# A three-layer feature-crossing kernel: high passes first, one adding DMA for both sums, a later 32-row subtraction, and one group moved from VectorE to GpSimd

## The chip, the core and the metric

The kernel runs on one NeuronCore of a Trainium2 chip. The metric is device time in microseconds (us). Before the change it is 568.38 us, the median of three runs (567.72 to 569.48). Engine names: PE is TensorE's matmul side, PEld its weight loads, DVE is VectorE, ACT is ScalarE, POOL is GpSimd, and SP is SyncE, which here only issues DMAs.

## What is computed

The reference is a compressed interaction network over `x` of 512 x 39 x 16 float32 values. Each of three layers multiplies every one of 39 fields with every row of the state `h` of the layer before, and contracts the products with weights to 128 rows. The first 64 rows of the first two layers are the next state; the other 64, and all 128 of the third, are the output, summed over the 16 values of `d`.

```python
for i, (W, b) in enumerate(zip(Ws, bs)):
    Wr = W.reshape(F0, Fk, L)
    z = jnp.einsum('bfd,bgd->bfgd', x, h)
    cur = jax.nn.relu(jnp.einsum('bfgd,fgl->bld', z, Wr) + b[None, :, None])
    if i != n - 1:
        h = cur[:, :L // 2]
        direct = cur[:, L // 2:]
    else:
        direct = cur
    outs.append(direct)
return jnp.concatenate(outs, axis=1).sum(-1)
```

The sizes are B = 512, F = 39, D = 16, L = 128.

## The kernel before, in words

The 16 values of `d` are 16 iterations. In each, the products of a layer are tiles of 128 rows by 512 columns: 7 for the first layer (called layer 0), 20 for each of the other two. They are made and consumed in groups of two tiles, 24 groups to an iteration, in the order that the table `STEPS` sets. This text numbers the groups of an iteration from 0 to 23, as `STEPS` does: 0 to 9 are layer 1, 10 to 13 the last four of layer 2 for the value of `d` before, 14 to 17 layer 0 for the value after, and 18 to 23 the first six of layer 2.

A tile is multiplied with its weights in one of two ways. A native tile is one float32 matmul (it shows as two records, `acc<-z,wn`). A split tile is cut into a high part `zh`, which ACT makes by rounding (`round_products`), and a low part `zl = z - zh`; it takes three passes of a faster format: `zh` with the high weights `wh`, `zh` with the low weights `wl`, and `zl` with `wh`. Tile 19 of layers 1 and 2 takes two passes, and the last tile of layer 0 takes one, since its low part is put into other rows of `zh` by a subtraction over 32 rows (`split`, where `s == C_LAST`, group 17).

So a group passes through four engines, each of which works through the groups in order:

- DVE multiplies (`make`, L383). For a group whose low part DVE makes itself, the product goes to `zv` in PSUM, otherwise to `z` in SBUF, a ring of 12 groups.
- ACT rounds to `zh` (`round_products`, L470), a ring of 8 groups.
- DVE (`split`, L396 and L393) or POOL (`split_products`, L591) subtracts. Which one is in `MIX`: `VV` is two tiles split by DVE, `PP` two by POOL, `PN` one split by POOL and one native, `V1` the single one of group 17. Per iteration POOL has 7 groups of two tiles and 11 of one; DVE has groups 0, 4, 10, 14 and 20 of two, and group 17. DVE does a `split` right behind the next group's `make`.
- PE runs the passes (`group`, L691): the native tile first, then tile by tile its three passes. Ahead of a group's first split pass stands one wait, for the low part.

Besides, ACT reads the accumulators out. `relu_out(0)` stands ahead of the rounding of group 22 and needs group 17 of PE: two activations to `h_in` (L480) and one to `direct01` (L484). `relu_out(1)` stands ahead of group 16 and needs group 9; `relu_last` (L491) behind the rounding of group 19 needs group 13. POOL adds what they leave to the sums: `add_first` (L605) behind group 1 and `add_last` (L598) behind group 21, each over 128 x 512.

Of the kernel before, what the change touches and what calls it, by code (L numbers as in the profile page):

```python
# [27 lines left out]
P = 128  # L28
# [20 lines left out]
       1: [VV, PN, PP, PN, VV, PN, PP, PN, PN, PS],  # L49
# [13 lines left out]
STEADY = 1  # L63
assert len(STEPS) % RING == 0 == len(STEPS) % HIGHS
# [131 lines left out]
def cin_kernel(nc, x3_rows, xr_rows, x_rows, w0a, w0b, w1, w1n, w2, w2n, b, ident_dram, out):  # L196
    with ExitStack() as ctx:
# [50 lines left out]
        added01, added2 = sem("added01"), sem("added2")  # L248
# [104 lines left out]
        def _(dve):  # L353
# [58 lines left out]
            dve.memset(sum01[:], 0.0).then_inc(cleared, 1)  # L412
            dve.memset(sum2[:], 0.0).then_inc(cleared, 1)
# [18 lines left out]
            dve.wait_ge(added01, D)  # L432
# [3 lines left out]
            dve.wait_ge(added2, D - 1)  # L436
            dve.scalar_tensor_tensor(sum2[:], acc[2][:], less[:, 2:3], sum2[:], ALU.max, ALU.add).then_inc(added2, 1)
            dve.wait_ge(added2, D)
# [11 lines left out]
        def _(act):  # L450
# [102 lines left out]
        def _(pool):  # L553
# [40 lines left out]
            def add_last(i):  # L594

                pool.wait_ge(acc_read[2], i)
                pool.wait_ge(added2, i)
                pool.tensor_tensor(sum2[:], sum2[:], direct2[:], ALU.add).then_inc(added2, 1)  # L598

            def add_first(i):  # L600

                pool.wait_ge(acc_read[1], i + 1)
                pool.wait_ge(acc_read[0], i + 2)
                pool.wait_ge(added01, i + 1)
                pool.tensor_tensor(sum01[:], sum01[:], direct01[:], ALU.add).then_inc(added01, 1)  # L605
# [14 lines left out]
            pool.wait_ge(cleared, 2)  # L620
# [7 lines left out]
            with pool.Fori(0, (D - 4) // 2) as pair:  # L628
# [9 lines left out]
        def _(pe):  # L638
            def group(i, s):
# [25 lines left out]
                order = [*range(v + p, n), *range(v + p)]  # L665
                for k in order:
                    if k == v + p:
                        pe.wait_ge(z_made, groups_over(i, s))
                    elif k == 0 and v:
                        pe.wait_ge(vect_split, vect_over(i, s))  # L670
                    elif k == 0:
                        pe.wait_ge(pool_split, pool_over(i, s))
                    t = GROUP * g + k
                    d = P
                    if from_stage(i, s):
                        d = Q if (layer, t) == (0, 6) else H if layer and t == HALF else P
                        terms = [(stage[0:d, stage_at(layer, t), :], z[0:d, slot, k, :])]
                    elif k >= v + p:
                        terms = [(wn[0:d, NATIVE[layer, t], :], z[0:d, slot, k, :])]
                    else:  # L680
                        at = SPLIT[layer, t]
                        hi, lo = zh[0:d, zh_at(i, s) + k, :], zl[0:d, slot, k, :]
                        if (layer, t) == (0, 6):
                            terms = [(wh[:, at, :], zh[:, zh_at(i, s) + k, :])]
                        elif layer and t == HALF:

                            terms = [(wh[:, at, :], hi), (wh[:, at, :], lo)]
                        else:
                            terms = [(wh[0:d, at, :], hi), (wl[0:d, at, :], hi), (wh[0:d, at, :], lo)]
                    for m, (w, zz) in enumerate(terms):  # L690
                        mm = pe.matmul(into[:], w, zz, start=first and k == order[0] and m == 0,  # L691
                                       stop=last and k == order[-1] and m == len(terms) - 1)
# [28 lines left out]
            pe.wait_ge(added01, D + 1)  # L721
# [3 lines left out]
            for n in range(2):  # L725
                pe.wait_ge(added2, D + 1 + n)
# [51 lines left out]
```

## Time and profile before

| what | value |
|---|---|
| median of three runs | 568.38 us |
| the profiled execution, device time | 568.63 us |
| span of its profile | 566.8 us |
| PE busy | 559.3 us (99%) |
| DVE busy | 534.3 us (94%) |
| POOL busy | 515.3 us (91%) |
| ACT busy | 388.8 us (69%) |
| granted clock of TensorE | 1.00 in all of the span |

The span is what the profiler saw between the first and the last instruction; the device time has 1.8 us more around it. A matmul's recorded end is modelled, and records overlap, so PE's pace is read from the distance between two starts and not from its busy share. The same goes for the small overlaps between records of the other engines: two neighbours' starts lie 0.05 to 0.1 us closer than the first one's duration.

### The profile page before, as it was taken

To read this page: it belongs to the slowest core of one execution; us is meant where nothing else is said; L and a number is where in the kernel's file an instruction comes from. 1 tells how busy PE (TensorE), PEld (TensorE's weight loads), DVE (VectorE), ACT (ScalarE), POOL (GpSimd) and SP (SyncE) were. 2 spreads that over 40 slices of the span, in tenths; PEclk is the share of its full clock that TensorE was granted. 3 is DMA by queue.
4 is the path that set the end of the run, shared out by engine and by line. 5 is a ranking of instruction groups with operands and counts; after the bars stand their busy time and mean duration, and the time that the engine had idled before them with its cause. 6 is when DMAs were issued, how large, how long until landed. Compare 5 with 4: busy or idle time off the path is not lost.

```text
span 566.8 us, 7638 instructions
## 1 busy us (share of the span) xinstructions
PE 559.3 (99%) x2013; PEld 374.8 (66%) x2013; DVE 534.3 (94%) x484; ACT 388.8 (69%) x517; POOL 515.3 (91%) x336
## 2 busy tenths in 40 slices
PE   8999999999999999999999999999999999999997
PEld 3445666767667676676766677676776766666665
DVE  4679999999999999999999999999999999999984
ACT  2364776967769676776967768586776967667562
POOL 2287999999999999999999999999999999999984
PEclk9999999999999999999999999999999999999999
DMA  8995991936739185581937639184672918540001
GB/s 329 424 413 218 423 417 57 341 145 256 262 102 348 68 324 194 199 317 69 324 127 274 244 138 356 35 346 161 226 292 80 364 75 286 215 149 0 1 2 37
DMA packets 21104, 122.41 MB, mean 216 GB/s; under 512 B 2401, under 2 KB 3553, under 8 KB 8929
## 3 DMA queue, kind: packets, MB, share of 16 engines
q1 hardware_dynamic: 21088, 122.24, 57.1%
q8 instruction: 6, 0.10, 0.1%
q14 instruction: 10, 0.07, 0.0%
HBM read 121.70 MB, written 0.52 MB: 216 GB/s over the span
## 4 chain that ended last, share of the span: by engine, by line
PE 85%; DMA 5%; POOL 3%; issue 3%; ACT 2%; DVE 1%; SPq 0%; POOLq 0%; ACTq 0%; DVEq 0%
PE acc L691 85%; DMA xr<-in_xr_rows 5%; POOL zl L591 2%; POOL wl L578 1%; DVE z L383 1%; ACT zh L470 1%; ACT h_in L480 0%; POOL sum L605 0%; DVE zv L383 0%; ACT direct L484 0%; DVE sum L442 0%; ACT x3p L498 0%; POOL wh L572 0%; PE acc L729 0%; SPq L314 0%
## 5 line engine op out<-in xcount | busy, mean ns | idle before, releaser
L591 POOL TENSOR_TENSOR zl<-z,zh 128x512 fp32r<-128x512 f32 (+1 forms) x273 | 461.1, 1724 | 21.8 <-ACT zh L470 21.7
L383 DVE TENSOR_TENSOR z<-xb,h_in 128x1024 f32<-128x1024 f32 x259 | 306.0, 1214 | 12.0 <-issue 5.5
L470 ACT ACTIVATE zh<-z 128x512 fp32r<-128x512 f32 (+1 forms) x273 | 216.1, 797 | 109.6 <-DVE z L383 95.5
L691 PE MATMUL acc<-zh,wh 128*128 128x512 f32 x546 | 283.3, 523 | 1.5 <-POOL zl L591 1.0
L691 PE MATMUL acc<-zl,wh 128*128 128x512 f32 x531 | 209.0, 394 | 0.0
L691 PE MATMUL acc<-zh,wl 128*128 128x512 f32 x500 | 196.7, 393 | 0.0
L691 PE MATMUL acc<-z,wn 128*128 128x512 f32 x334 | 170.3, 591 | 0.0
L691 PEld LDWEIGHTS acc<-zh,wh 128*128 128x128 f32 x546 | 102.6, 188 | 70.0 <-issue 39.8
L691 PEld LDWEIGHTS acc<-zh,wl 128*128 128x128 f32 x500 | 94.1, 188 | 53.5 <-issue 40.6
L691 PEld LDWEIGHTS acc<-zl,wh 128*128 128x128 f32 x531 | 99.6, 188 | 23.0
L470 ACT ACTIVATE zh<-zv 128x1024 fp32r<-128x1024 f32 (+1 forms) x91 | 87.0, 956 | 38.9 <-DVE zv L383 36.7
L396 DVE TENSOR_TENSOR zl<-zv,zh 128x1024 fp32r<-128x1024 f32 x76 | 93.1, 1225 | 0.5
L383 DVE TENSOR_TENSOR zv<-xb,h_in 128x1024 f32<-128x1024 f32 x61 | 74.6, 1223 | 0.0
L691 PEld LDWEIGHTS acc<-z,wn 128*128 128x128 f32 x334 | 62.7, 188 | 13.9
L383 DVE TENSOR_TENSOR z<-xr,x3p 128x1024 f32<-128x1024 f32 (+1 forms) x34 | 40.6, 1198 | 3.9 <-DMA xr<-in_xr_rows 3.8
L480 ACT ACTIVATE h_in<-acc,bias 64x512 f32<-64x512 f32 x62 | 40.1, 646 | 1.7 <-PE acc L691 0.5
L691 PE MATMUL acc<-z,xb 128*128 128x512 f32 (+2 forms) x78 | 35.1, 600 | 1.2 <-DVE xb L418 1.0
L578 POOL TENSOR_TENSOR wl<-xb,wh 128x128 fp32r<-128x128 f32 (+1 forms) x23 | 12.5, 572 | 21.7 <-ACT wh L458 21.5
L383 DVE TENSOR_TENSOR zv<-xr,x3p 128x1024 f32<-128x1024 f32 (+1 forms) x30 | 28.7, 956 | 0.1
L691 PEld LDWEIGHTS acc<-z,xb 128*128 128x128 f32 (+2 forms) x78 | 14.2, 189 | 21.5 <-issue 19.7
L484 ACT ACTIVATE direct<-acc,bias 64x512 f32<-64x512 f32 x30 | 20.5, 684 | 0.7
L605 POOL TENSOR_TENSOR sum<-sum,direct 128x512 f32<-128x512 f32 x15 | 19.5, 1303 | 0.0
(36 smaller groups left out, 84.4 us busy)
## 6 DMA issues: line engine op xcount, KB each, us to landing
xb<-in_x_rows SPq DMA_DIRECT2D x80, 1024.0 KB, 6.1
xr<-in_xr_rows SPq DMA_DIRECT2D x15, 1024.0 KB, 5.4
xr<-in_xr_rows SPq DMA_DIRECT2D x16, 768.0 KB, 4.6
x<-in_x_rows SPq DMA_DIRECT2D x16, 256.0 KB, 3.2
xb<-in_w SPq DMA_DIRECT2D x2, 768.0 KB, 12.5
xr<-in_xr_rows SPq DMA_DIRECT2D x2, 512.0 KB, 5.2
xb<-in_w SPq DMA_DIRECT2D x2, 512.0 KB, 10.4
xb<-in_w0a SPq DMA_DIRECT2D x1, 448.0 KB, 4.6
```

The lines of the kernel that those rows point to most:

```text
L383: dve.tensor_tensor(to, xs[0:rw, t0:t0 + n, :], h[layer][0:rw, :].unsqueeze(1).to_broadcast([rw, n, B]), ALU.mult).then_inc(z_made, 1)
L396: dve.tensor_tensor(zl[0:rw, slot, :, :], zv[0:rw, :, :], zh[0:rw, zh_at(i, s):zh_at(i, s) + 2, :].bitcast(F32), ALU.subtract).then_inc(ve ...
L470: act.activation(zh[0:rw, zh_at(i, s):zh_at(i, s) + k, :], src, ACT.Copy).then_inc(zh_ready, 1)
L480: act.activation(h[layer + 1][half * H:(half + 1) * H, :], acc[layer][0:H, :], ACT.Relu, bias=bias[0:H, layer:layer + 1]).then_inc(h_ready ...
L484: act.activation(direct, acc[layer][H:L, :], ACT.Relu, bias=bias[H:L, layer:layer + 1]).then_inc(acc_read[layer], 1)
L578: pool.tensor_tensor(wl[:, at:at + many, :], stage[:, s0:s0 + many, :], wh[:, at:at + many, :].bitcast(F32), ALU.subtract).then_inc(w_spli ...
L591: pool.tensor_tensor(zl[0:rw, slot, 0:p, :], z[0:rw, slot, 0:p, :], hi.bitcast(F32), ALU.subtract).then_inc(pool_split, 1)
L605: pool.tensor_tensor(sum01[:], sum01[:], direct01[:], ALU.add).then_inc(added01, 1)
L691: mm = pe.matmul(into[:], w, zz, start=first and k == order[0] and m == 0, stop=last and k == order[-1] and m == len(terms) - 1)
```

## The change

Four edits are made together.

1. The passes of a group are ordered by kind: native first, then all high ones (`zh` with `wh` and with `wl`), then the low ones (`zl` with `wh`). The high ones wait for ACT's rounding (`zh_ready`), and the low ones alone for the subtraction.
2. Group 4 changes from `VV` to `PP`: its low part of two tiles is made by POOL instead of DVE.
3. The 32-row subtraction of group 17 on DVE stands behind the product of group 19 instead of 18.
4. `add_first` and `add_last` are gone. `direct01` and `direct2` are halves of one buffer, the two sums of another, and behind group 1 POOL issues one DMA that adds 128 x 1024 values onto the sums in memory. The first two iterations of POOL stand outside its loop.

```diff
-       1: [VV, PN, PP, PN, VV, PN, PP, PN, PN, PS],
+       1: [VV, PN, PP, PN, PP, PN, PP, PN, PN, PS],
...
-        direct01 = sb("direct01", [P, B], F32)
-        direct2 = sb("direct2", [P, B], F32)
-        sum01 = sb("sum01", [P, B], F32)
-        sum2 = sb("sum2", [P, B], F32)
+        direct = sb("direct", [P, 2, B], F32)
+        sums = sb("sums", [P, 2, B], F32)
+        direct01, direct2, sum01, sum2 = direct[:, 0, :], direct[:, 1, :], sums[:, 0, :], sums[:, 1, :]
...
-                waiting = None
+                split_after = {}
                 for s in steps_of(i):
                     make(i, s, par)
-                    if waiting is not None:
-                        split(i, waiting)
-                    waiting = s if mix(i, s)[0] else None
-                if waiting is not None:
-                    split(i, waiting)
+                    if mix(i, s)[0]:
+                        split_after[s + (2 if s == C_LAST else 1)] = s
+                    if s in split_after:
+                        split(i, split_after.pop(s))
+                for s in split_after.values():
+                    split(i, s)
...
-                if layer == 1:
-                    act.wait_ge(added01, i + 1)
+                if layer == 1 and not (isinstance(i, int) and i < 1):
+                    act.wait_ge(summed, 16 * i)
...
-                act.wait_ge(added2, i)
+                act.wait_ge(summed, 16 * i)
...
-            def add_last(i):
...
-            def add_first(i):
...
             def iteration(i):
                 number = isinstance(i, int)
                 for s in steps_of(i):
+                    due = s == 1 and not (number and i < 1)
+                    if due:
+                        pool.wait_ge(acc_read[0], i + 1)
+                        pool.wait_ge(acc_read[1], i)
+                        if number and i == 1:
+                            pool.wait_ge(added01, 1)
+                            pool.wait_ge(added2, 1)
+                        else:
+                            pool.wait_ge(acc_read[2], i - 1)
+                            pool.wait_ge(summed, 16 * (i - 1))
                     split_products(i, s)
-                    if s == 1 and not (number and i < 1):
-                        add_first(i - 1)
-                    if s == B_LAST + LAG[2] + 1 and not (number and (i < 1 or i == D - 1)):
-                        add_last(i)
+                    if due:
+                        pool.dma_start(sums[:], direct[:], accum_op=ALU.add).then_inc(summed, 16)
...
+                        parts += [(HIGH, wh[:, at, :], hi), (LOW, wh[:, at, :], lo)]
+                        if not (layer and t == HALF):
+                            parts += [(HIGH, wl[:, at, :], hi)]
+                parts.sort(key=lambda part: part[0])
+                for m, (kind, w, zz) in enumerate(parts):
+                    if m == 0 or kind != parts[m - 1][0]:
+                        if kind == WHOLE:
+                            pe.wait_ge(z_made, groups_over(i, s))
+                        elif kind == HIGH:
+                            pe.wait_ge(zh_ready, rounded_over(i, s))
+                        elif v:
+                            pe.wait_ge(vect_split, vect_over(i, s))
                         else:
+                            pe.wait_ge(pool_split, pool_over(i, s))
+                    mm = pe.matmul(into[:], w, zz, start=first and m == 0, stop=last and m == len(parts) - 1)
```

What stands on POOL from group 1 on, in the iteration behind the loop. First the kernel before; a subtraction of one tile is `128x512`, of two `128x1024`:

```order
L591 TENSOR_TENSOR zl<-z,zh 128x512
L605 TENSOR_TENSOR sum<-sum,direct 128x512
L591 TENSOR_TENSOR zl<-z,zh 128x1024
L591 TENSOR_TENSOR zl<-z,zh 128x512 x2
L591 TENSOR_TENSOR zl<-z,zh 128x1024
```

The changed kernel, the same place (groups 1 to 6):

```order
L590 TENSOR_TENSOR zl<-z,zh 128x512
L608 DMA sums<-direct 128x1024
L590 TENSOR_TENSOR zl<-z,zh 128x1024
L590 TENSOR_TENSOR zl<-z,zh 128x512
L590 TENSOR_TENSOR zl<-z,zh 128x1024
L590 TENSOR_TENSOR zl<-z,zh 128x512
L590 TENSOR_TENSOR zl<-z,zh 128x1024
```

Between groups 1 and 6 the addition has become the issue of a DMA, and a subtraction over two tiles (group 4) has come in.

The five passes of group 8 on PE in the loop, with what each waits for. Before:

```order
L691 MATMUL acc<-zh,wh 128x512 [waits pool_split]
L691 MATMUL acc<-zh,wl 128x512
L691 MATMUL acc<-zl,wh 128x512
L691 MATMUL acc<-zh,wh 128x512
L691 MATMUL acc<-zl,wh 128x512
```

After:

```order
L688 MATMUL acc<-zh,wh 128x512 [waits zh_ready]
L688 MATMUL acc<-zh,wl 128x512
L688 MATMUL acc<-zh,wh 128x512
L687 REGISTER_ALU
L688 MATMUL acc<-zl,wh 128x512 [waits pool_split]
L688 MATMUL acc<-zl,wh 128x512
```

The wait for POOL has moved behind three passes; in a group of two full tiles it moves behind four, in a group with one split tile behind two.

## Rows read from the trace of the kernel before

**Rows 1.** The page: busy time of each engine, share of the span, instructions.

```profile
PE 559.3 (99%) x2013; PEld 374.8 (66%) x2013; DVE 534.3 (94%) x484; ACT 388.8 (69%) x517; POOL 515.3 (91%) x336
```

**Rows 2.** Busy time by stretch: start and end, length, engines, clock, DMA share, GB/s.

```profile
274.00:308.00 34.00, 34.00 (x127) 23.52 (x126) 33.55 (x31) 25.11 (x33) 32.95 (x21) 1.00 0.58 216
```

**Rows 3.** Waits by engine and line: us in total, times, longest.

```profile
PEld acc L691 <- POOL zl L591: 15.1, 47, 0.7
DVE zh L393 <- ACT zh L470: 5.7, 14, 0.4
```

**Rows 4.** Timeline of ACT (start, duration): group 17's copy, twice.

```profile
275.37 0.60 ACT L498 ACTIVATE x3p<-x 128x512 f32<-128x512 f32 x1
...
309.16 0.60 ACT L498 ACTIVATE x3p<-x 128x512 f32<-128x512 f32 x1
```

**Rows 5.** Timeline of PE: group 17; groups 1 and 2; group 8's fourth pass; group 17.

```profile
279.68 0.61 PE L691 MATMUL acc<-zh,wh 128*128 128x512 f32 x2
...
291.31 0.40 PE L691 MATMUL acc<-zh,wl 128*128 128x512 f32 x1
291.54 0.40 PE L691 MATMUL acc<-zl,wh 128*128 128x512 f32 x1
291.88 0.50 PE L691 MATMUL acc<-zh,wh 128*128 128x512 f32 x1
292.22 0.40 PE L691 MATMUL acc<-zh,wl 128*128 128x512 f32 x1
...
301.51 0.39 PE L691 MATMUL acc<-zh,wh 128*128 128x512 f32 x1
...
313.48 0.62 PE L691 MATMUL acc<-zh,wh 128*128 128x512 f32 x2
```

**Rows 6.** Timeline of ACT: `relu_out(0)`'s first two, then the roundings of groups 22 and 23.

```profile
280.15 1.31 ACT L480 ACTIVATE h_in<-acc,bias 64x512 f32<-64x512 f32 x2
282.19 1.58 ACT L470 ACTIVATE zh<-z 128x1024 fp32r<-128x1024 f32 x2
```

**Rows 7.** Timeline of POOL: groups 22, 23, 1; `add_first`; 2, 3, 5; then 6, 8.

```profile
283.33 4.88 POOL L591 TENSOR_TENSOR zl<-z,zh 128x1024 fp32r<-128x1024 f32 x3
288.15 1.32 POOL L605 TENSOR_TENSOR sum<-sum,direct 128x512 f32<-128x512 f32 x1
289.41 4.91 POOL L591 TENSOR_TENSOR zl<-z,zh 128x1024 fp32r<-128x1024 f32 x3
294.49 2.41 POOL L591 TENSOR_TENSOR zl<-z,zh 128x1024 fp32r<-128x1024 f32 x1 [0.17 <-ACT zh L470]
...
298.11 2.39 POOL L591 TENSOR_TENSOR zl<-z,zh 128x1024 fp32r<-128x1024 f32 x1
```

**Rows 8.** Groups by form, 104 to 444 us: busy, mean ns, idle before.

```profile
L591 POOL TENSOR_TENSOR zl<-z,zh 128x1024 fp32r<-128x1024 f32 x71 | 170.2, 2404 | 9.7 <-ACT zh L470 9.7
L591 POOL TENSOR_TENSOR zl<-z,zh 128x512 fp32r<-128x512 f32 x111 | 141.4, 1295 | 0.0
L396 DVE TENSOR_TENSOR zl<-zv,zh 128x1024 fp32r<-128x1024 f32 x50 | 61.2, 1225 | 0.0
```

**Rows 9.** A DMA's issue in SP's timeline; DMA issues by line, us to landing.

```profile
203.50 0.33 SPq L269 DMA_DIRECT2D xr<-in_xr_rows  x1
...
xr<-in_xr_rows SPq DMA_DIRECT2D x16, 768.0 KB, 4.6
```

**Rows 10.** Timeline of the first steady iteration: POOL groups 2 on and 6 on; PE group 8.

```profile
52.26 4.88 POOL L591 TENSOR_TENSOR zl<-z,zh 128x1024 fp32r<-128x1024 f32 x3 [0.23 <-ACT zh L470]
57.98 12.10 POOL L591 TENSOR_TENSOR zl<-z,zh 128x1024 fp32r<-128x1024 f32 x7 [0.84 <-ACT zh L470]
...
64.03 0.50 PE L691 MATMUL acc<-zh,wh 128*128 128x512 f32 x1 [0.21 <-POOL zl L591]
```

**Rows 11.** Timeline of PE near the end: group 18 of the last iteration.

```profile
546.18 0.40 PE L691 MATMUL acc<-zl,wh 128*128 128x512 f32 x1
547.36 0.47 PE L691 MATMUL acc<-zh,wh 128*128 128x512 f32 x1 [0.78 <-POOL zl L591]
```

More of the change, by code:

```diff
@@ L63 @@
 STEADY = 1
+WHOLE, HIGH, LOW = range(3)
 assert len(STEPS) % RING == 0 == len(STEPS) % HIGHS
@@ L246, in cin_kernel @@
         acc_read = {n: sem(f"acc{n}_read") for n in (0, 1, 2)}
-        added01, added2 = sem("added01"), sem("added2")
+        added01, added2, summed = sem("added01"), sem("added2"), sem("summed")
         blank_ready, cleared, less_ready = sem("blank_ready"), sem("cleared"), sem("less_ready")
@@ L400, in iteration @@
             def iteration(i, par):
[L402 removed]
+                split_after = {}
                 for s in steps_of(i):
                     make(i, s, par)
[L405 to L413 removed]
+                    if mix(i, s)[0]:
[4 more added lines that the diff above has]
+                    split(i, s)
+            dve.memset(sums[:], 0.0).then_inc(cleared, 1)
             folded, first = stage_at(0, 0), STEP[0, 0]
@@ L431, in _ @@
             dve.wait_ge(group_used, groups_over(D - 1, A_LAST))
-            dve.wait_ge(added01, D)
+            dve.wait_ge(summed, 16 * (D - 1))
             dve.scalar_tensor_tensor(sum01[H:L, :], acc[1][H:L, :], less[H:L, 1:2], sum01[H:L, :],
@@ L435, in _ @@
             dve.wait_ge(group_used, groups_over(D - 1, B_LAST))
-            dve.wait_ge(added2, D - 1)
             dve.scalar_tensor_tensor(sum2[:], acc[2][:], less[:, 2:3], sum2[:], ALU.max, ALU.add).then_inc(added2, 1)
-            dve.wait_ge(added2, D)
+            dve.wait_ge(added2, 2)
             dve.wait_ge(group_used, groups_over(D, B_LAST))
@@ L619, in _ @@
             pool.wait_ge(bias_in, 16)
-            pool.wait_ge(cleared, 2)
+            pool.wait_ge(cleared, 1)
             pool.tensor_scalar(less[:], bias[:], -1.0, None, ALU.mult).then_inc(less_ready, 1)
@@ L627, in _ @@
             split_weights(2, W2_ORDER, SPLIT_GROUPS[0] + SPLIT_GROUPS[1])
-            with pool.Fori(0, (D - 4) // 2) as pair:
+            iteration(1)
+            iteration(2)
+            with pool.Fori(1, (D - 4) // 2) as pair:
                 iteration(2 * pair + 1)
@@ L663, in group @@
                     pe.wait_ge(w0_native, sum(ly == 0 for ly, _ in NATIVE))
[L665 to L672, printed above, removed]
+                parts = []
@@ L673, in group @@
+                for k in [*range(v + p, n), *range(v + p)]:
                     t = GROUP * g + k
-                    d = P
                     if from_stage(i, s):
                         d = Q if (layer, t) == (0, 6) else H if layer and t == HALF else P
-                        terms = [(stage[0:d, stage_at(layer, t), :], z[0:d, slot, k, :])]
+                        parts += [(WHOLE, stage[0:d, stage_at(layer, t), :], z[0:d, slot, k, :])]
                     elif k >= v + p:
-                        terms = [(wn[0:d, NATIVE[layer, t], :], z[0:d, slot, k, :])]
+                        parts += [(WHOLE, wn[:, NATIVE[layer, t], :], z[:, slot, k, :])]
+                    elif s == C_LAST:
+                        parts += [(LOW, wh[:, SPLIT[layer, t], :], zh[:, zh_at(i, s) + k, :])]
@@ L680, in group @@
                     else:
                         at = SPLIT[layer, t]
[L682 to L687, printed above, removed]
-                        else:
-                            terms = [(wh[0:d, at, :], hi), (wl[0:d, at, :], hi), (wh[0:d, at, :], lo)]
@@ L690, in group @@
-                    for m, (w, zz) in enumerate(terms):
-                        mm = pe.matmul(into[:], w, zz, start=first and k == order[0] and m == 0,
-                                       stop=last and k == order[-1] and m == len(terms) - 1)
+                        hi, lo = zh[:, zh_at(i, s) + k, :], zl[:, slot, k, :]
+                        parts += [(HIGH, wh[:, at, :], hi), (LOW, wh[:, at, :], lo)]
+                        if not (layer and t == HALF):
+                            parts += [(HIGH, wl[:, at, :], hi)]
@@ L720, in _ @@
             pe.wait_ge(ident_in, 16)
-            pe.wait_ge(added01, D + 1)
+            pe.wait_ge(added01, 2)
             for k in range(B // P):
@@ L725, in _ @@
             for n in range(2):
-                pe.wait_ge(added2, D + 1 + n)
+                pe.wait_ge(added2, 3 + n)
                 for k in range(half_rows):
```

7 lines of the change are left out of this document (removed).

## The prediction

> **What bounds the kernel now.** I read the page first. PE is busy 99% of the span, DVE 94%, POOL 91% and ACT 69% [rows 1]. Averages hide stages, so next I took the busy time by stretch: in the middle, over 34 us, PE shows 34.00, DVE 33.55, POOL 32.95 and ACT 25.11, at a full clock [rows 2]. Three engines are full at once, and the reader is to see there that none can be called the bound from its share. So I looked for the period and for who waits. Group 17's copy on ACT starts at 275.37 and again at 309.16: an iteration takes 33.79 us [rows 4]. PE waits for POOL's subtraction 47 times, 15.1 us in all, but those are weight loads, which partly hide beside a running matmul [rows 3]. What PE truly loses shows in the distance of its starts: passes follow each other by 0.23 (291.31 to 291.54), and at group 2 twice by 0.34 [rows 5]. Such longer steps occur three times an iteration, two at group 2 and one at group 22: 3 x 0.11 = 0.33 us. Everything else on PE is its own work, so PE alone would need 33.79 - 0.33 = 33.46 us.
>
> Then I followed who ends when, around one loop. Group 17 starts on PE at 279.68; ACT, whose `relu_out(0)` needs it, starts at 280.15 and rounds group 22 from 282.19, after the three activations of the read-out; POOL subtracts group 22 from 283.33 [rows 5 to 7]. From there POOL runs through to group 8, whose subtraction ends at 298.11 + 2.39 = 300.50 [rows 7]. PE's fourth pass of group 8 starts at 301.51, so its first, three steps of 0.23 earlier, at 300.82: POOL was 0.3 us ahead. PE then has 11.97 us of uninterrupted work until the next group 17, at 313.48 [rows 5]. So there is a closed loop PE 17, ACT, POOL 22 to 8, PE 8 to 17, with 0.3 us to spare of 33.79. This loop is what I price the change on.
>
> **High passes first.** Nothing is added to PE's work: the same 104 fast passes and 11 native tiles. One satisfied wait more in each group costs nothing I can see. The low passes may now come later by the high ones that stand ahead of the wait: 4 x 0.23 = 0.92 in a group of two full tiles, and 3 x 0.23 = 0.69 in group 8. That takes the 0.33 us an iteration away, if POOL is not later than before; what is late next is then group 8.
>
> **32-row subtraction one group on.** DVE waits for ACT ahead of it 14 times, 5.7 us in all: 0.41 an iteration [rows 3]. That wait goes. ACT has rounded group 17 by 275.37 and PE takes it at 279.68 [rows 4, 5], 4.3 us later, so the step back by one product, about 1.2 us, hides. If it came late once at the start, where nothing is ahead yet, the wait of PE for POOL that follows there would take it up [rows 10]. I count zero.
>
> **Group 4 from DVE to POOL.** DVE loses a subtraction of 1.22 us; together with the 0.41 above it would be 1.6 us faster than PE per iteration. Since DVE may run ahead only by its ring, it will wait for PE instead; this gains nothing by itself. POOL gets one more subtraction over two tiles: 2.40 busy, and 2.35 from start to start, since neighbours overlap by 0.05 (three that last 2.40, 1.30 and 1.30 take 4.82); one tile is 1.25 in the same way [rows 7, 8]. It stands between groups 3 and 5, inside the loop above.
>
> **Sums by one DMA.** Off POOL go `add_first`, 289.41 - 288.15 = 1.26, and `add_last`, 1.25. But only `add_first` stands in the loop's stretch (behind group 1). `add_last` stands behind group 21, ahead of group 22, and group 22's subtraction waits for ACT's rounding, which ends at about 283.25 whatever POOL does before [rows 6, 7]. Its 1.25 us becomes idle time of POOL. On goes the issue of a DMA on POOL, which this trace never shows; call its hold on POOL E. Below: SP's issue of a DMA takes 0.33 [rows 9]. Above: the 1.3 us of the addition it replaces. POOL has to write down the same transfer by its own cores instead of a queue's, so I take a value near the upper row, E = 1.0, and keep 0.33 and 1.3 for the range. The landing is hidden: a DMA of 768 KB lands in 4.6 us [rows 9], this one has 512 KB, and ACT asks for it at group 16, shortly before the copy at 309.16 [rows 4], well over 15 us after the issue.
>
> The Trainium skill, "DMA: Bandwidth & Descriptors", section on latency and other measured facts, puts the first byte of a GpSimd-issued DMA at about 1 us and blames the emission of descriptors by the Q7 cores; with E so, the sum would be the one I give. No row here shows it.
>
> **The sum.** The loop after the change, from PE's group 17:
>
> - to POOL's start of group 22: 283.33 - 279.68 = 3.65
> - POOL groups 22, 23 and 1: 288.15 - 283.33 = 4.82
> - the DMA's issue: E
> - POOL groups 2 to 7, of which three (2, 4, 6) at 2.35 and three at 1.25: 10.80
> - POOL group 8 to its end: 2.39
> - to PE, and PE's restart behind a wait (0.34 in place of 0.23): 0.05 + 0.11
> - PE from the first low pass of group 8 to group 17: 313.48 - 301.51 = 11.97
>
> That is 33.79 + E, against 33.79 now. The HIGH order's 0.69 is already in it, as the fourth pass is where the wait stands. So 1.0 us is added in each of 14 iterations, i = 2 to 15: +14.0. In the first steady iteration PE already waits for POOL at group 8 [rows 10]. POOL stood idle 0.84 us before group 6 and 0.23 before group 2 (that one takes E up, as the addition's 1.29 goes): 2.35 - 0.84 - 0.69 = +0.8. At the end, group 18 of the last iteration starts 1.18 us after its forerunner, of which 0.23 is normal; with four high passes ahead the wait is covered: -1.0 [rows 11]. In all 568.63 + 14.0 + 0.8 - 1.0 = 582.4 us, against the profiled execution's own 568.63, which is 0.25 over the median of the runs; I leave it there. With E = 0.33 it is 573.0, with 1.3 it is 586.6.
>
> **Rivals.**
>
> *PE becomes the only bound (faster).* POOL's own work is 8 x 2.35 + 11 x 1.25 = 32.55, plus E. For E up to 0.9 that is below PE's 33.46. If ACT's rounding of group 22 came earlier than I read, POOL could start its stretch sooner and the loop would not close. Then 0.33 goes in 14 iterations (-4.6), 1.0 at the end, and some 0.9 at the start where PE waits for POOL: 562.1. For it: DVE and ACT do run further ahead after the change. Against it: between PE's group 17 and the rounding stand three activations that need PE's result, and ACT was at most some hundredths late for it.
>
> *The issue costs POOL next to nothing.* E near 0, as if another unit did it: 33.79 against 33.79, and 568.63 + 0.8 - 1.0 = 568.4. Against it: the queue that issues is POOL's, in order.
>
> *The issue costs more than the addition,* half as much again as the upper row, E = 2: 568.63 + 28 + 0.8 + 0.5 - 1.0 = 597. Nothing in the trace speaks for or against it.
>
> *POOL is held for the whole transfer.* Then E = 4.6 [rows 9], the loop is 38.4, and 568.63 + 14 x 4.6 + 0.8 + 3.1 - 1.0 = 636. The Trainium skill, "Perfetto Trace Analysis", section on the per-instruction lifecycle, says of a GpSimd-issued DMA that the record ends when the last core has written its last descriptor, and that transfer begins earlier if they don't fit the buffer; by that rule a small buffer would bring this case about. No row here shows it.
>
> *The change doesn't do what it says.* If group 4 stayed the last thing PE waits for rather than group 8, the price would be smaller; but POOL's lateness only grows up to group 8, and the slack there is 0.69 and not 0.92. I give it no own time.
>
> **How the numbers follow.** Forecast (E from 0.33 to 1.5): 0.63, own range 573 to 589. PE alone: 0.16. Issue free: 0.05. About E = 2: 0.12. Whole transfer: 0.04. A difference under 0.3% (1.7 us) counts as none, about what a measurement of this kernel can tell. Faster: the PE case, 0.16. Same: the free issue and a sliver of the forecast, 0.06. Slower: the rest, 0.78. The range of 566 to 597 leaves out the PE case, most of it below 566, and the whole transfer.
>
> **What would show it.** Right: the distance of two copies of group 17 on ACT near 34.8; PE's waits gone at groups 2 and 22 and one wait of about E per iteration between the third and fourth pass of group 8; POOL idle over 1 us ahead of group 22, behind ACT; DVE with several waits and a busy share down by 3 or 4 points; the DMA's record on POOL near 1.0. Wrong: a period of 33.5 with PE never waiting, or POOL's record of the DMA far from 1 us, which moves the time by 14 us for each us.

## The result: 580.4 us, 2.1% slower

The changed kernel takes 580.39 us (median of 4 runs, 579.99 to 580.78); the kernel before, timed beside it, 568.28 us (4 runs, 567.72 to 569.48). The ratio is 1.0212, 95% interval 1.0196 to 1.0228. The forecast was 582.4 us.

The page of the changed kernel, first busy time, then the chain that ended last (by engine), and the rows of the adding DMA on POOL and from its issue to its landing:

```profile
span 578.2 us, 7831 instructions
PE 561.6 (97%) x2013; PEld 375.1 (65%) x2013; DVE 520.5 (90%) x468; ACT 385.8 (67%) x517; POOL 525.2 (91%) x337
PE 4%; POOL 3%; ACT 1%; issue 0%; DVE 0%; POOLq 0%; DVEq 0%; ACTq 0%
L608 POOL DMA_DIRECT2D sums<-direct x15 | 13.3, 887 | 0.0
sums<-direct POOLq DMA_DIRECT2D x15, 512.0 KB, 4.5
```

PE falls from 99% to 97% and DVE from 94% to 90%, while POOL stays at 91% [rows 1]. PE's loss is what lengthens the time, and no other engine has filled up to explain it, so the waits have to be followed. The chain is of no help here: it covers only some 8% of the span. The waits by engine and line say where the circle runs (us in all, times, longest):

```profile
ACT h_in L479 <- PE acc L688: 44.2, 28, 3.0
POOL zl L590 <- ACT zh L469: 25.2, 21, 3.6
PEld acc L688 <- POOL zl L590: 23.4, 32, 1.1
DVE zl L396 <- ACT zh L469: 15.7, 26, 1.0
PE acc L688 <- POOL zl L590: 9.3, 16, 0.6
```

ACT waits for PE, POOL for ACT, and PE for POOL: that is a circle. Before, PE's weight loads waited for POOL 47 times, now 32 times but longer; DVE's 14 waits ahead of the 32-row subtraction [rows 3] are gone. One iteration on POOL, then the rows of PE and of ACT that stand at the loop's corners (start, duration):

```profile
289.07 4.90 POOL L590 TENSOR_TENSOR zl<-z,zh 128x1024 fp32r<-128x1024 f32 x3 [1.26 <-ACT zh L469]
293.90 0.89 POOL L608 DMA_DIRECT2D sums<-direct  x1
294.51 28.03 POOL L590 TENSOR_TENSOR zl<-z,zh 128x1024 fp32r<-128x1024 f32 x16
...
285.44 0.61 PE L688 MATMUL acc<-zh,wh 128*128 128x512 f32 x2
...
307.07 0.40 PE L688 MATMUL acc<-zh,wh 128*128 128x512 f32 x1
308.08 0.73 PE L688 MATMUL acc<-zl,wh 128*128 128x512 f32 x2 [0.61 <-POOL zl L590]
...
320.17 0.62 PE L688 MATMUL acc<-zh,wh 128*128 128x512 f32 x2
...
285.87 1.33 ACT L479 ACTIVATE h_in<-acc,bias 64x512 f32<-64x512 f32 x2 [2.19 <-PE acc L688]
287.93 1.58 ACT L469 ACTIVATE zh<-z 128x1024 fp32r<-128x1024 f32 x2
```

Read it as a circle. PE's group 17 starts at 285.44, and ACT, which had been waiting for it for 2.19 us, starts `relu_out(0)`. POOL, idle for 1.26 us behind ACT, begins group 22 at 289.07 and runs without a gap through the DMA's issue to group 8. PE's third pass of group 8 starts at 307.07, and the fourth, the first low one, only at 308.08 instead of 0.23 us later. Then PE runs through to the next group 17, at 320.17. That is 34.73 us here; on the mean from the third to the last group 17 it is 34.70, against 33.79 before [rows 4].

Set against the kernel before, by the starts of PE's group 17 in the two traces (span 566.8 and 578.2):

| stretch | before | after | difference |
|---|---|---|---|
| start to the first group 17 | 40.88 | 41.06 | +0.2 |
| first to second | 35.94 | 35.60 | -0.3 |
| second to third | 33.93 | 35.30 | +1.4 |
| third to fifteenth, 12 iterations | 405.77 | 416.41 | +10.6 |
| fifteenth to the last pass | 45.55 | 45.07 | -0.5 |
| all | 562.1 | 573.4 | +11.4 |

### The profile page after: what moved, and what is told of

It reads as the page before. It is cut to its first block and busy times, and to the rows that moved or that the text cites. A ratio compares the mean times of both kernels' runs of the same rounds, so it can differ in the third digit from the quotient of the medians.

```text
span 578.2 us, 7831 instructions
## 1 busy us (share of the span) xinstructions
PE 561.6 (97%) x2013; PEld 375.1 (65%) x2013; DVE 520.5 (90%) x468; ACT 385.8 (67%) x517; POOL 525.2 (91%) x337
## 3 DMA queue, kind: packets, MB, share of 16 engines
q1 hardware_dynamic: 21088, 122.24, 55.8%
q0 software_dynamic: 2160, 7.87, 7.2%
## 5 line engine op out<-in xcount | busy, mean ns | idle before, releaser
L590 POOL TENSOR_TENSOR zl<-z,zh 128x512 fp32r<-128x512 f32 (+1 forms) x288 | 498.2, 1952 | 25.2 <-ACT zh L469 25.2
L383 DVE TENSOR_TENSOR z<-xb,h_in 128x1024 f32<-128x1024 f32 x274 | 319.6, 1215 | 18.8 <-issue 8.0
L469 ACT ACTIVATE zh<-z 128x512 fp32r<-128x512 f32 (+1 forms) x288 | 230.5, 810 | 95.3 <-DVE z L383 85.8
L688 PE MATMUL acc<-zh,wh 128*128 128x512 f32 x546 | 280.4, 518 | 0.8 <-DVE zh L393 0.8
L688 PE MATMUL acc<-zl,wh 128*128 128x512 f32 x531 | 182.8, 400 | 10.1 <-POOL zl L590 9.3
L688 PEld LDWEIGHTS acc<-zl,wh 128*128 128x128 f32 x531 | 97.1, 188 | 44.2 <-POOL zl L590 23.4
L396 DVE TENSOR_TENSOR zl<-zv,zh 128x1024 fp32r<-128x1024 f32 x61 | 74.7, 1225 | 15.9 <-ACT zh L469 15.7
L469 ACT ACTIVATE zh<-zv 128x1024 fp32r<-128x1024 f32 (+1 forms) x76 | 71.4, 939 | 25.5 <-DVE zv L383 24.8
L383 DVE TENSOR_TENSOR zv<-xb,h_in 128x1024 f32<-128x1024 f32 x46 | 56.4, 1226 | 9.2 <-ACT h_in L479 6.4
L608 POOL DMA_DIRECT2D sums<-direct x15 | 13.3, 887 | 0.0
```

Of the source, the lines that this page charges most:

```text
L383: dve.tensor_tensor(to, xs[0:rw, t0:t0 + n, :], h[layer][0:rw, :].unsqueeze(1).to_broadcast([rw, n, B]), ALU.mult).then_inc(z_made, 1)
L396: dve.tensor_tensor(zl[0:rw, slot, :, :], zv[0:rw, :, :], zh[0:rw, zh_at(i, s):zh_at(i, s) + 2, :].bitcast(F32), ALU.subtract).then_inc(ve ...
L469: act.activation(zh[0:rw, zh_at(i, s):zh_at(i, s) + k, :], src, ACT.Copy).then_inc(zh_ready, 1)
L590: pool.tensor_tensor(zl[0:rw, slot, 0:p, :], z[0:rw, slot, 0:p, :], hi.bitcast(F32), ALU.subtract).then_inc(pool_split, 1)
L608: pool.dma_start(sums[:], direct[:], accum_op=ALU.add).then_inc(summed, 16)
L688: mm = pe.matmul(into[:], w, zz, start=first and m == 0, stop=last and m == len(parts) - 1)
```

## The theories

Loop: time follows what stands on POOL between group 22 and group 8, as that stretch closes a circle with PE and ACT. Group 4's subtraction and the DMA stand in it. Rival A: POOL's work in all is the bound, wherever it stands. Rival B: the adding DMA costs by its traffic, not by POOL's hold. Rival C: one of the other edits costs something. The table gives every kernel that was run; "period" is the distance of PE's group 17 in the middle of its trace. The kernel before had a median of 568.0 to 568.7 in these sets.

| kernel | pass order | late 32-row | group 4 on POOL | sums | period | us | ratio, 95% |
|---|---|---|---|---|---|---|---|
| before | | | | adds | 33.79 | 568.3 | 1 |
| after | x | x | x | DMA | 34.70 | 580.4 | 1.0196 to 1.0228 |
| e1_dve4 | x | x | | DMA | 33.49 | 563.7 | 0.9901 to 0.9935 |
| e2_nosum | x | x | x | none | 34.06 | 571.2 | 1.0035 to 1.0076 |
| e3_adds | x | x | x | adds | 35.10 | 585.6 | 1.0285 to 1.0320 |
| e9_dma21 | x | x | x | DMA elsewhere | 34.06 | 571.2 | 1.0035 to 1.0069 |
| e12_split0 | x | x | x | none | 33.87 | 567.3 | 0.9970 to 0.9988 |
| e7_move4 | | | x | adds | 35.77 | 596.2 | 1.0473 to 1.0508 |
| e6_dma | | | | DMA | 33.79 | 569.6 | 1.0018 to 1.0039 |
| e4_high | x | | | adds | 33.79 | 566.8 | 0.9969 to 0.9988 |
| e5_late | | x | | adds | 33.79 | 567.2 | 0.9972 to 0.9990 |
| e8_highlate | x | x | | adds | 33.49 | 562.6 | 0.9885 to 0.9915 |
| e10_best | x | x, but not at the start | | DMA | 33.49 | 563.2 | 0.9897 to 0.9927 |
| e11_early0 | x | x, but not at the start | | adds | 33.49 | 561.1 | 0.9858 to 0.9891 |

## Experiments on the loop

**e1_dve4: the changed kernel with group 4 back on VectorE.**

```diff
-       1: [VV, PN, PP, PN, PP, PN, PP, PN, PN, PS],
+       1: [VV, PN, PP, PN, VV, PN, PP, PN, PN, PS],
```

> All edits but one: group 4 stays with VectorE. Loop theory (the time is set by a closed loop PE group 17, ACT's read-out, GpSimd from group 22 to group 8, PE from group 8 to group 17): the loop loses one two-tile subtraction of 2.35 us and is 33.79 + 0.90 - 2.35 = 32.3 us, under PE's own 33.46 per iteration, so PE alone sets the period: 33.46, and the time is about 562 us, faster than both kernels. Rival (the new pass order or the added waits on PE cost time by themselves): the period stays above 34 us and the time above 573 us.

563.7 us, period 33.49. So the moved group costs 580.4 - 563.7 = 16.7 us, more than all that is lost, and the other three edits together make the kernel before 0.8% faster. That puts rival C out for the three together; one of them, the DMA, does cost something at the start (e6_dma below), which is also why this kernel is not at the expected 562. In the steady part PE's starts show no wait; of POOL, its weight loads say:

```profile
PEld acc L688 <- POOL zl L590: 2.6, 8, 0.5
```

**e2_nosum: the changed kernel without the adding DMA** (it leaves out all parts of the sums but the first and the last).

```diff
-                    due = s == 1 and not (number and i < 1)
+                    due = False
...
-                act.wait_ge(summed, 16 * i)
```

> All four edits, but the adding DMA and every wait for it are left out, so the sums lack all parts but the first and the last. Loop theory: the hold of 0.90 us leaves the loop, which becomes 33.79: about 568 us. Rival (GpSimd's total work sets the time): its work is 8 x 2.35 + 11 x 1.25 = 32.55 us per iteration, under PE's 33.46, so PE alone would set it: about 562 us. Rival (the order on PE costs time): 575 us or more.

571.2 us, period 34.06: the DMA costs 580.4 - 571.2 = 9.2 us, or 0.64 an iteration. The loop of the prediction, with E = 0, ought to have given 33.79. The trace shows what came in between, on POOL, DVE and ACT in turn:

```profile
285.22 4.89 POOL L588 TENSOR_TENSOR zl<-z,zh 128x1024 fp32r<-128x1024 f32 x3 [1.22 <-ACT zh L470]
290.27 20.59 POOL L588 TENSOR_TENSOR zl<-z,zh 128x1024 fp32r<-128x1024 f32 x12 [0.16 <-ACT zh L470]
...
283.50 1.23 DVE L383 TENSOR_TENSOR zv<-xb,h_in 128x1024 f32<-128x1024 f32 x1 [0.79 <-ACT h_in L478]
286.75 1.23 DVE L396 TENSOR_TENSOR zl<-zv,zh 128x1024 fp32r<-128x1024 f32 x1 [0.90 <-ACT zh L470]
...
289.13 1.77 ACT L470 ACTIVATE zh<-z 128x1024 fp32r<-128x1024 f32 x2 [1.90 <-DVE z L383]
```

With the issue gone, POOL has groups 22, 23 and 1 done early and stops ahead of group 2 for ACT. ACT had waited 1.90 us for group 2's product; DVE makes it behind its subtraction of group 0, which waited 0.90 us for a rounding that ACT does only after those of groups 22 and 23; and all of it starts from the `h_in` that comes of group 17. This is a second circle through PE's group 17, of 34.06 us, right under the first one of 34.70.

**e12_split0: e2_nosum with VectorE's subtraction of group 0 one product later.**

```diff
-                        split_after[s + (2 if s == C_LAST else 1)] = s
+                        split_after[s + (2 if s in (0, C_LAST) else 1)] = s
```

> As the kernel without the adding DMA (it leaves the sums over d out), and VectorE's subtraction of group 0 stands one product later, behind group 2's product. There, GpSimd waited 0.2 us an iteration for ScalarE's rounding of group 2, whose product VectorE began only after it had waited 0.90 us for the rounding of group 0. Theory: with that out of the way the loop is 3.63 + 4.85 + 13.30 + 12.06 = 33.84 us instead of 34.06, 14 x 0.22 = 3.1 us less than 571.2: about 568.1 us, and GpSimd doesn't wait ahead of group 2. Rival: something else holds 34.06 (GpSimd's total, TensorE): 571.2 us as without this edit.

567.3 us, period 33.87, where 568.1 and 33.84 were expected. POOL no longer stops ahead of group 2, and DVE goes straight on to that group's product:

```profile
283.57 27.82 POOL L588 TENSOR_TENSOR zl<-z,zh 128x1024 fp32r<-128x1024 f32 x16 [1.21 <-ACT zh L470]
...
282.98 2.35 DVE L383 TENSOR_TENSOR z<-xb,h_in 128x1024 f32<-128x1024 f32 x2
```

The second circle is shown, and with it out of the way the first one can be measured bare, as group 0's subtraction is no part of it. The issue of the DMA costs it 34.70 - 33.87 = 0.83 us an iteration; 0.19 of that was hidden behind the second circle in e2_nosum.

**e3_adds: all edits but the sums, which stay two additions.**

```diff
-                        pool.dma_start(sums[:], direct[:], accum_op=ALU.add).then_inc(summed, 16)
+                        add_first(i - 1)
...
+                        add_last(i)
```

> High passes first, late 32-row subtraction and group 4 on GpSimd, but the two additions as before in place of the DMA. Loop theory: one addition of 1.26 us stands in the loop in place of 0.90: 35.05 us per iteration, 0.36 more than the changed kernel in 14 iterations: about 585 us. Rival (the DMA's traffic, not its hold on GpSimd, costs the time): faster than the changed kernel, under 578 us.

585.6 us, period 35.10. An addition takes 1.26 us in the stretch [rows 7]; in the DMA's place it costs 35.10 - 34.70 = 0.40 more, so the DMA takes 1.26 - 0.40 = 0.86 there. Two differences of periods thus give 0.83 and 0.86 for E.

**e9_dma21: the same DMA, behind group 21 instead of group 1** (with two buffers for what ACT reads out, and the identity matrix loaded at the end).

```diff
-                    due = s == 1 and not (number and i < 1)
...
+                    if s == STEP[2, 3]:
+                        pool.wait_ge(acc_read[0], i + 1)
```

> All four edits, but the adding DMA is issued behind group 21 and not behind group 1, so outside the loop, where GpSimd stands idle 1.26 us for ACT; for that the read-outs go to two buffers in turn, and the identity is loaded at the end into a buffer that is free by then. Loop theory: the same DMA costs nothing there; the loop is 33.79 and the time about 568 to 569 us. Rival (GpSimd's total work, 32.55 + 0.90 = 33.45): about 562 us. Rival (the DMA's traffic or anything else of it costs the time): still 579 to 581 us.

571.2 us, period 34.06: to a hundredth the period of the kernel with no DMA, though not the 33.79 and 568 to 569 us expected; the second circle stands here too (0.16 us of waiting ahead of group 2 in the last row below). POOL does the same work as in the changed kernel, and about as much is moved in memory (8.00 MB against 7.87); only the place is different. Rival A and, for the steady part, rival B fall. On POOL, the DMA now stands where it waits for ACT anyway (its hold takes the idle time ahead of group 22 from 1.22 to 0.48):

```profile
283.63 0.77 POOL L615 DMA_DIRECT2D sums<-direct  x1
284.89 4.87 POOL L592 TENSOR_TENSOR zl<-z,zh 128x1024 fp32r<-128x1024 f32 x3 [0.48 <-ACT zh L470]
289.92 25.34 POOL L592 TENSOR_TENSOR zl<-z,zh 128x1024 fp32r<-128x1024 f32 x14 [0.16 <-ACT zh L470]
```

**e7_move4: the kernel before with group 4 on POOL and nothing else.**

```diff
-       1: [VV, PN, PP, PN, VV, PN, PP, PN, PN, PS],
+       1: [VV, PN, PP, PN, PP, PN, PP, PN, PN, PS],
```

> Group 4's subtraction on GpSimd is the only edit; additions, pass order and 32-row subtraction as before. Loop theory: POOL's stretch from group 22 to group 8 gets 2.35 us, of which 0.3 to 0.4 is slack, and the wait stands ahead of all passes of group 8: period 35.7 to 35.8 us, time 595 to 598 us; POOL idles over 1 us an iteration ahead of group 22. Rival (POOL's work in all is the bound, wherever it stands): 8 x 2.35 + 11 x 1.25 + 2 x 1.25 = 35.05, time about 586 us, with POOL never idle.

596.2 us, period 35.77, both inside what the loop gave (35.7 to 35.8), ten us above what POOL's total gave. POOL stops for 0.64 us in each iteration ahead of group 22 (not over 1 us, as expected) and still sets the pace:

```profile
293.97 1.31 POOL L598 TENSOR_TENSOR sum<-sum,direct 128x512 f32<-128x512 f32 x1
295.92 4.88 POOL L591 TENSOR_TENSOR zl<-z,zh 128x1024 fp32r<-128x1024 f32 x3 [0.64 <-ACT zh L470]
300.76 1.30 POOL L605 TENSOR_TENSOR sum<-sum,direct 128x512 f32<-128x512 f32 x1
...
308.07 0.50 PE L691 MATMUL acc<-zh,wh 128*128 128x512 f32 x1 [0.40 <-POOL zl L591]
311.67 0.50 PE L691 MATMUL acc<-zh,wh 128*128 128x512 f32 x1 [0.39 <-POOL zl L591]
```

In the first two of these lines the addition of `add_last` stands ahead of idle time and costs nothing; the one behind group 1 is paid in full. The last two are waits of PE, ahead of all passes of groups 4 and 6. The other three edits give back 596.2 - 580.4 = 15.8 us of what the move costs alone.

## Experiments on the other edits

**e4_high and e5_late: the pass order alone; the later 32-row subtraction alone.**

```diff
+                parts.sort(key=lambda part: part[0])
...
+                        elif kind == HIGH:
+                            pe.wait_ge(zh_ready, rounded_over(i, s))
```

```diff
-                    waiting = s if mix(i, s)[0] else None
+                    if mix(i, s)[0]:
+                        split_after[s + (2 if s == C_LAST else 1)] = s
```

> Only the pass order, the rest as before. Theory PE waits (the 0.33 us per iteration that PE loses behind GpSimd is all that keeps it from 33.46): the period falls to 33.46 and the time to about 563 us. Theory two full engines (VectorE's own work with its wait of 0.41 us for ACT also fills 33.79 us): the waits at groups 2 and 22 go, but PE waits elsewhere, the period stays at 33.7 to 33.8, and only the end gains its 1.0 us: about 567 us.

> Only the later 32-row subtraction. Both theories: PE still waits for GpSimd at groups 2 and 22, so nothing is gained in the steady part: 33.8 us per iteration, 568 us, or up to 1 us more, since PE waits for this subtraction at the start. Rival (VectorE alone sets the pace): 33.4, about 563 us.

566.8 and 567.2 us; neither shortens the period of 33.79. The late subtraction was expected at 568 or up to 1 us more; that it is 1.0 under the kernel before was not followed up, beyond 0.3 of it that lies in the last distance (33.83 against 34.09). What each leaves standing, first of the pass order alone, then of the late subtraction alone:

```profile
DVE zh L394 <- ACT zh L471: 5.8, 14, 0.4
```

```profile
PEld acc L692 <- POOL zl L592: 20.0, 73, 0.4
```

With the pass order alone DVE still loses its 0.41 us in each iteration, and its work (about 33.4) and this wait make up the 33.79. With the late subtraction alone that wait is gone and PE still waits for POOL, more often than before (73 times against 47).

**e8_highlate: both of them, the sums by additions, group 4 on VectorE.** Its diff is the two above.

> Pass order and later 32-row subtraction, with both additions as before and group 4 on VectorE. Theory PE waits: the same as the pass order alone, about 563 us. Theory two full engines: only now both are under 33.79, the period falls to 33.5 and the time to about 563.5 us, 3 to 4 us under the pass order alone.

562.6 us, period 33.49. Two limits of the same length stood side by side, one by DVE's work and wait, one by PE's waits for POOL; only taking both away shows. The second was not followed round to a closed path, and why the two agree to a hundredth is not shown. Here PE is the bound: none of its starts in this stretch of one period comes later than its own passes ask. DVE, with 33.40 busy, is only a tenth of a microsecond behind (length, then busy time of PE, PEld, DVE, ACT, POOL, clock, DMA share, GB/s):

```profile
276.00:309.50 33.50, 33.50 (x128) 23.67 (x126) 33.40 (x31) 24.96 (x33) 32.86 (x21) 1.00 0.57 219
```

**e6_dma: the adding DMA alone.** Its diff is the part on sums, `direct` and `add_first` of the change.

> The adding DMA is the only edit; group 4 stays on VectorE, pass order and 32-row subtraction as before. Loop theory: POOL's stretch from group 22 to group 8 loses the addition's 1.26 us and gets the DMA's hold of about 0.9, so PE waits less for POOL, but VectorE's chain (its own work and its 0.41 us wait for ACT at group 17) still needs 33.79 us an iteration: period of group 17 33.79, time 567 to 568.5 us. Rival (VectorE's wait is only a reflection of PE's pace, POOL was the bound): period 33.5, time about 563.5 us.

569.6 us, above the 567 to 568.5 of the loop theory; the rival's 563.5 is far off, and so is its period: it stays 33.79. In the steady part POOL has gained time and idles three times an iteration behind ACT (0.57 is ahead of group 6; the third, 0.72 us, is ahead of group 16):

```profile
284.27 4.90 POOL L589 TENSOR_TENSOR zl<-z,zh 128x1024 fp32r<-128x1024 f32 x3 [1.26 <-ACT zh L468]
289.11 0.87 POOL L607 DMA_DIRECT2D sums<-direct  x1
289.75 5.14 POOL L589 TENSOR_TENSOR zl<-z,zh 128x1024 fp32r<-128x1024 f32 x3
295.45 6.00 POOL L589 TENSOR_TENSOR zl<-z,zh 128x1024 fp32r<-128x1024 f32 x3 [0.57 <-ACT zh L468]
```

What makes it slower lies at the start: from the first group 17 to the third it takes 71.3 us, the kernel before 69.9 (whose first comes 0.7 later). The timeline of DVE shows a wait there that the kernel before has not; below it the same place in the changed kernel, and in e2_nosum, which has no adding DMA:

```profile
58.78 2.35 DVE L383 TENSOR_TENSOR z<-xb,h_in 128x1024 f32<-128x1024 f32 x2 [1.67 <-DMA xb<-in_x_rows]
```

```profile
58.42 2.35 DVE L383 TENSOR_TENSOR z<-xb,h_in 128x1024 f32<-128x1024 f32 x2 [2.63 <-DMA xb<-in_x_rows]
```

```profile
57.34 2.35 DVE L383 TENSOR_TENSOR z<-xb,h_in 128x1024 f32<-128x1024 f32 x2 [0.99 <-DMA xb<-in_x_rows]
```

1.67 against none with group 4 on VectorE, 2.63 against 0.99 with it on POOL: with the first adding DMA, DVE waits about 1.65 us longer for one load of `xb`. e9_dma21, which issues its DMAs at another place, shows 1.00 there, as if it had none. The DMA is in flight just ahead of the wait: issued at 49.87, with a landing 5.4 us after. DMA busy and GB/s from 48 to 60 us in the changed kernel, in 40 slices of 0.3 us:

```profile
DMA  0000000000099999999919789999998999999999
GB/s 0 0 0 0 27 0 0 0 0 0 27 191 205 191 177 191 191 164 205 218 14 355 218 355 382 410 410 437 410 410 355 437 437 437 410 437 437 437 389 403
```

From 51.3 to 54.0 us the 16 engines are full and move 164 to 218 GB/s, where from 55.8 us on they mostly move over 400. Of that first stretch, the queues and the load issued in it (KB, us to landing):

```profile
q0 software_dynamic: 127, 0.52, 113.2%
xb<-in_x_rows SPq DMA_DIRECT2D x1, 1024.0 KB, 6.4
```

The only packets in it are the adding DMA's, 0.52 MB of them (a packet over the edge counts in full, hence the share over 100%), although SP issues the load of `xb` at 51.91. In the steady part the loads come early enough to take that; here, just behind the start, they do not. The Trainium skill says in "DMA: Bandwidth & Descriptors", "Issuing engines are not separate DMA queues", that DMAs share the same 16 engines and interleave, whoever issues them. The trace agrees on the sharing, with DVE's 1.65 us; of interleaving it shows little here, as the load's packets come behind nearly all of the other's. So rival B is right once, for about a microsecond, and wrong for the other 14 iterations.

**e10_best and e11_early0: the 32-row subtraction is not put off in iteration 0**; e10_best on e1_dve4 (sums by DMA), e11_early0 on e8_highlate (sums by additions). The same line in both:

```diff
-                        split_after[s + (2 if s == C_LAST else 1)] = s
+                        split_after[s + (1 if s != C_LAST else 0 if isinstance(i, int) and i < 1 else 2)] = s
```

> The changed kernel with group 4 back on VectorE, and in the first iteration alone the 32-row subtraction right behind its own product, while VectorE has nothing else to do. In the run without that PE waits 1.0 us for it at 40 us. Loop theory: PE sets the pace, so what PE loses at the start is lost for good: 563.7 - 1.0 = 562.7 us. Rival (the start is set by weights and loads behind it): no change, 563.7 us.

> Pass order and later 32-row subtraction (sums by two additions, group 4 on VectorE), but in iteration 0 the 32-row subtraction stands right behind its own product. If the 1 us that PE waits there once at the start is lost for good: 561.6 us. If it is given back by waits in the second iteration, as it was mostly with the adding DMA: 562.3 us or more, no different from the kernel without this edit (562.6).

In iteration 0 nothing is ahead, and PE waits for this subtraction in group 17; the row of e8_highlate:

```profile
42.17 0.47 PE L694 MATMUL acc<-zh,wh 128*128 128x512 f32 x1 [0.83 <-DVE zh L394]
```

Its distance from the start before is 1.2 us instead of 0.23, so 1.0 is lost. With the edit this wait is gone from both kernels. With the DMA, 563.7 becomes 563.2, which can't be told from no change: the iteration behind takes 34.53 instead of 33.85, as DVE, ahead by more, meets the late `xb` (1.63 us of waiting, 1.18 in e1_dve4). With additions nothing stands there, every distance from the second group 17 on is 33.49, and 562.6 becomes 561.1. A microsecond of the 1.5 is the wait. In the one trace of each, another one lies ahead of it: DVE's first product behind 37 us starts at 37.93 in e11_early0 and at 38.95 in e8_highlate. Over all 14 traces it lies between 37.84 and 38.95, with no order by edits.

e11_early0 beats both kernels: 1.25% under the one before (0.9858 to 0.9891), 3.3% under the changed one. Its busy times, and its chain by engine:

```profile
PE 554.4 (99%) x2013; PEld 377.8 (68%) x2013; DVE 534.7 (96%) x484; ACT 389.4 (70%) x517; POOL 514.5 (92%) x336
PE 97%; DMA 1%; DVE 0%; SPq 0%; issue 0%; ACT 0%; DVEq 0%
```

## The prediction, step by step

**The loop** held, corner by corner. From group 17 to POOL's group 22 it took 3.63 (3.65 predicted), groups 22, 23 and 1 took 4.83 (4.82), groups 2 to 7 took 10.83 (10.80), and PE from group 8's first low pass to group 17 took 12.09 (11.97 and the 0.11 of the restart). PE's waits at groups 2 and 22 went, and a distance of 1.0 us stands between the third and fourth pass of group 8, as said. Not foreseen is a second, smaller wait each iteration, at group 6 (0.22 + 0.11 us; POOL is late there too). By the loop it costs nothing, as PE would only reach group 8 earlier and wait longer there; no run separates it. One reading was too smooth: before the change POOL does not run through to group 8, but waits 0.17 us for ACT ahead of group 6 [rows 7]; in the changed kernel that wait is gone, as in the sum.

**E** was the mis-sized term, by little: 1.0 predicted, 0.83 to 0.86 by the differences of periods, 0.89 in the profile's record. With the bare loop of 33.87 (e12_split0) in place of 33.79, the period is 33.79 + 0.91 and not + 1.0: over 14 iterations 12.7 us and not 14.0. The bounds of 0.33 and 1.3 held. The time to the DMA's first byte, which the prediction set beside E, is another size here: the first adding DMA starts at 49.87 and moves its data in the slices from 51.3 on, over 1.4 us later, while its record on POOL is 1.03 us long there.

**E = 0 would not have given 33.79.** The prediction said that with a free issue the kernel would stand at 568.4. It missed the second circle, over `h_in`, DVE's wait of 0.90 for group 0's rounding and ACT's rounding of group 2; e2_nosum took 571.2. The miss moved nothing in the forecast, because the first circle is the longer one, but the rival "costs next to nothing" was priced 3 us too low.

**The first steady iteration, +0.8,** looks wrong in the table: at the second group 17 the changed kernel is 0.2 us ahead. The difference lies in how the two traces start. DVE's products in iteration 0, first the kernel before, then the changed one:

```profile
22.50 2.35 DVE L383 TENSOR_TENSOR z<-xb,h_in 128x1024 f32<-128x1024 f32 x2 [0.98 <-DMA xb<-in_x_rows]
38.80 1.22 DVE L383 TENSOR_TENSOR z<-xb,h_in 128x1024 f32<-128x1024 f32 x1 [2.85 <-issue]
```

```profile
21.54 2.35 DVE L383 TENSOR_TENSOR z<-xb,h_in 128x1024 f32<-128x1024 f32 x2 [0.17 <-DMA xb<-in_x_rows]
37.84 1.22 DVE L383 TENSOR_TENSOR z<-xb,h_in 128x1024 f32<-128x1024 f32 x1 [2.85 <-issue]
```

A load came 0.8 us later in the trace before, and DVE's work from there on lies 0.96 us later. Counted from the product at 38 us, the second group 17 follows in 76.82 - 38.80 = 38.02 us before the change and in 76.65 - 37.84 = 38.81 us after it: +0.79, as forecast. In the same count POOL starts group 2 13.46 and 13.48 us later, so E is hidden there, as the prediction had it; e2_nosum, without the DMA, takes 38.85 us to the second group 17.

**The late subtraction** makes PE wait 0.98 us in group 17 of iteration 0, where it waited 0.34 before. In the changed kernel POOL's lateness at group 8 takes that up, and the zero held. Where POOL is not late the wait is paid: about a microsecond between e8_highlate and e11_early0.

**Between the second and the third group 17** stands a step that failed: 0.5 us more than the steady 0.9. The adding DMA makes `xb` late; the prediction counted only POOL's hold and the landing of this DMA, not what else waits for the same engines. The kernels without a DMA there (e2_nosum, e3_adds, e9_dma21) have their plain period between these two.

**The end** was better than -1.0: the last stretch is 0.5 shorter though it holds one more iteration's 0.9, so -1.4. The end's wait fell from 0.95 to 0.1, and more goes there than that one.

**The sum** of the misses: 14 x (0.91 - 1.0) = -1.3 for the loop, +0.5 for the late `xb`, -0.4 for the end, and -0.3, as the kernel before had a distance of 34.09 ahead of its last group 17 where the sum has 33.79 for all. That is -1.5, and the forecast's 13.8 us become 12.3; the medians differ by 12.1. The spans of the two traces differ by 11.4, since the changed kernel's had the earlier start by 0.96. Most of what the forecast has too much is the size of E; that the late `xb` and the better end cancel is luck.

**Pass order.** "Takes the 0.33 away, if POOL is not later" is right only together with the later subtraction. Alone it leaves 33.79 (e4_high), since DVE with its 0.41 needs just as long. The prediction had PE, DVE and POOL at 34.00, 33.55 and 32.95 of 34 us and named one circle only.

**The rivals.** PE as the only bound did not come about here, but its period of 33.46 is real: 33.49 in the four kernels that keep group 4 on VectorE and have both of the other edits. A hold for the whole transfer is out: POOL's next subtraction starts 0.61 us after the DMA's start, and it lands 4.5 us after. The Trainium skill, "Perfetto Trace Analysis", section on the per-instruction lifecycle, ends a GpSimd-issued DMA's record when the last core has written its last descriptor; 0.89 against 4.5 agrees with a record that does not hold the transfer.

## What to carry to other kernels

Three engines at 91 to 99% are not to be balanced by their totals: find the closed path (who waits for whom, back to the same instruction), and price an edit by whether it lands on it. A subtraction for which POOL had room by its total (32.55 and 0.9 us of work against PE's 33.46) cost 16.7 us because it stood in the 19 us that the closed path spends on POOL, and the same DMA, put where POOL idles anyway, cost nothing. When two limits have the same length, an edit on one of them shows nothing; try the edits in pairs before calling them useless. And look at the first iterations apart: nothing runs ahead yet, so what is hidden later can be paid there once, and two traces can differ there by a microsecond that no edit made.

## What was not expected of the hardware

POOL's records overlap around a DMA's issue. The DMA's record is 0.89 us long, yet the next subtraction's starts 0.61 us after the DMA's start, and the records behind it are longer, until POOL next waits. By shape, 104 to 444 us of the changed kernel:

```profile
L590 POOL TENSOR_TENSOR zl<-z,zh 128x1024 fp32r<-128x1024 f32 x79 | 204.6, 2623 | 12.6 <-ACT zh L469 12.6
L590 POOL TENSOR_TENSOR zl<-z,zh 128x512 fp32r<-128x512 f32 x108 | 153.1, 1498 | 0.0
L608 POOL DMA_DIRECT2D sums<-direct x10 | 8.8, 878 | 0.0
```

Against 2404 and 1295 ns before [rows 8] both are 0.2 us longer on the mean, though the starts lie no further apart (10.83 for the six groups 2 to 7). So a longer record is no slower work: 0.61 and the 0.29 that reappear at the end of group 8 (2.68 there against 2.39) make 0.90, near the 0.83 to 0.86 by which the loop grows. Whoever reads only the distance of starts finds 0.61 and is 0.2 too low; the record's length was the better measure here. Where the DMA stands ahead of idle time (e9_dma21) the two shapes are back at 2416 and 1309 ns.
